# Products of ones on TensorE in six waits of a routed-experts and attention kernel

## What was changed

A function that multiplies a 128 x 128 matrix of ones (bf16) with ones spread over 512 columns into bank 5, and six calls of it, with 6, 14, 22, 14, 12 and 28 products. Nothing reads the products.

```diff
+            def keep_busy(times):
+
+                for _ in range(times):
+                    nc.tensor.matmul(bank[5][:].rearrange("p (n c) -> p n c", c=P), ones16[:],
+                                     ones16[:].unsqueeze(1).to_broadcast([P, 512 // P, P]), start=True, stop=True)
...
+            pe.wait_ge(consts, 4)
+            keep_busy(6)
             pe.wait_ge(ident_set, 2)
             pe.wait_ge(router_in, 16)
             nc.tensor.transpose(router_ps[:, 0:E], router_rows[:], ident[0:E, 0:E]).then_inc(router_T_ps, 1)
...
             transpose_both(NORM_OF_ROUTE[0])
             logits(0)
             pe.wait_ge(consts, 13)
+            keep_busy(14)
             ranks(0)
+            keep_busy(22)
             rows(0)
+            keep_busy(14)
             pe.wait_ge(w2_in, 16 * E // 2)
...
             attend(0)
+            pe.wait_ge(attended[1], 3)
+            keep_busy(12)
             for h in range(2):
                 pe.wait_ge(attended[h], HALF)
             transpose_both(NORM_OF_ROUTE[2])
...
             attend(1)
+            pe.wait_ge(attended[1], HALF + 3)
+            keep_busy(28)
             for h in range(2):
                 pe.wait_ge(attended[h], 2 * HALF)
```

## The program it belongs to

```python
def _L0_attn_ref(x, Qw, Kw, Vw):
    Q = x @ Qw
    K = x @ Kw
    V = x @ Vw
    ...
    scores = jnp.einsum('bqd,bkd->bqk', Q, K) / jnp.sqrt(jnp.asarray(d, x.dtype))
    scores = scores + mask
    attn = jax.nn.softmax(scores, axis=-1)
    return jnp.einsum('bqk,bkd->bqd', attn, V)

def _L0_ffn_ref(x, router_w, w1, w2):
    ...
    probs = jax.nn.softmax(xf @ router_w.T, axis=-1)
    topv, topi = jax.lax.top_k(probs, 2)
    topv = topv / (topv.sum(axis=-1, keepdims=True) + 1e-09)
    cw = (jax.nn.one_hot(topi, e, dtype=xf.dtype) * topv[..., None]).sum(axis=1)
    h = jax.nn.gelu(jnp.einsum('td,edh->teh', xf, w1), approximate=False)
    y = jnp.einsum('teh,ehd->ted', h, w2)
    out = jnp.einsum('te,ted->td', cw, y)
    return out.reshape(b, s, d)
x = x + 0.5 * _L0_ffn_ref(_layernorm(x, axis=-1), L0_ffn_router_w, L0_ffn_w1, L0_ffn_w2)
x = x + _L0_attn_ref(_layernorm(x, axis=-1), L0_attn_Qw, L0_attn_Kw, L0_attn_Vw)
x = x + 0.5 * _L0_ffn_ref(_layernorm(x, axis=-1), L0_ffn_router_w, L0_ffn_w1, L0_ffn_w2)
```

## Where the time went without the edit

| what | value |
|---|---|
| median of 3 runs | 420.96 us (420.66 to 422.45) |
| the profiled execution, its span | 419.4 us, 417.6 us |
| TensorE busy | 277.4 us, 66% |
| VectorE, ScalarE, GpSimd busy | 152.9, 143.9, 159.5 us |
| mean granted clock of TensorE | 0.813 |

### Its profile

How to read it: one execution, slowest core, us unless ns; L and a number is a source line. 1 busy time by engine, 2 the same in 40 slices (tenths; PEclk the granted TensorE clock), 3 DMA queues, 4 the chain that set the end, 5 groups by cost and what they waited for, 6 DMA issues and landing times.

```text
span 417.6 us, 6711 instructions
## 1 busy us (share of the span) xinstructions
PE 277.4 (66%) x1985; PEld 253.8 (61%) x1986; DVE 152.9 (37%) x675; ACT 143.9 (34%) x280; POOL 159.5 (38%) x187
## 2 busy tenths in 40 slices
PE   3227359981299339998375881599737999697830
PEld 2217259981299229985164651589727999597720
DVE  5691015710121003575159751456202232132234
ACT  4212125521154024644133241265214555343320
POOL 4447710067424720006700577000770006566650
PEclk9999559996589658999567766669957999998885
DMA  7913230122185210111200011101212222223124
GB/s 248 322 34 95 52 32 27 40 59 55 39 222 176 58 38 28 38 40 45 57 6 1 2 44 50 46 27 52 76 63 58 72 72 70 61 67 83 41 66 151
DMA packets 34254, 29.33 MB, mean 70 GB/s; under 512 B 4824, under 2 KB 29152, under 8 KB 34224
## 3 DMA queue, kind: packets, MB, share of 16 engines
q1 hardware_dynamic: 29312, 18.65, 14.9%
q0 software_dynamic: 4768, 9.78, 9.5%
q10 hardware_dynamic: 144, 0.52, 0.3%
HBM read 15.68 MB, written 13.26 MB: 69 GB/s over the span
## 4 chain that ended last, share of the span: by engine, by line
PE 52%; issue 16%; another core or an unknown queue 11%; DVE 10%; POOL 3%; DMA 3%; ACT 2%; ACTq 1%; SPq 0%; POOLq 0%; DVEq 0%
PE bank L1073 20%; PE bank L1085 18%; POOL xb_first L476 3%; PE bank L1143 3%; PE bank L1064 2%; PE bank L1123 2%; DVE xs L871 2%; PE bank L1014 1%; PE bank L1030 1%; PE bank L1107 1%; PE bank L1133 1%; ACT w_block L567 1%; DMA y_rows<-final_rows 1%; DVE xa L732 1%
## 5 line engine op out<-in xcount | busy, mean ns | idle before, releaser
L1073 PE MATMUL bank<-xT,w_block 128*128 128x128 f32 x736 | 113.7, 301 | 41.5 <-issue 30.1
L1073 PEld LDWEIGHTS bank<-xT,w_block 128*128 128x128 f32 x736 | 102.9, 214 | 46.6 <-issue 36.0
L1085 PE MATMUL bank<-w_sb,act 128*128 x736 | 106.7, 292 | 17.2 <-issue 11.6
L573 ACT ACTIVATE act<-bank 128x512 f32<-128x512 f32 x92 | 54.9, 597 | 159.8 <-remote 91.0
L1085 PEld LDWEIGHTS bank<-w_sb,act 128*128 128x128 f32 x736 | 98.1, 208 | 19.5 <-issue 19.5
L857 DVE COPY yb<-bank 128x128 f32<-128x128 f32 x92 | 26.6, 290 | 185.8 <-PE bank L1085 96.7
L500 POOL DMA_INDIRECT y_rows<-slots_out,slot_of x48 | 46.0, 959 | 66.1 <-DMA slots_out<-yb 52.0
L476 POOL DMA_INDIRECT xb_first<-xn_rows,row_in x46 | 43.7, 949 | 58.9 <-issue 43.8
L567 ACT COPY w_block<-w_sb 128x512 f32 x92 | 56.4, 613 | 20.4 <-issue 19.0
L511 POOL DMA_INDIRECT final_rows<-yb,row_of x23 | 22.4, 974 | 50.2 <-DVE row_of L847 38.8
L844 DVE COPY xT<-bank 128x128 f32<-128x128 f32 x92 | 26.1, 283 | 17.7 <-remote 10.6
(11 more groups left out here) (124 smaller groups left out, 247.9 us busy)
## 6 DMA issues: line engine op xcount, KB each, us to landing
slots_out<-yb SPq DMA_DIRECT2D x69, 64.0 KB
w_sb<-in_L_ffn_w SPq DMA_DIRECT2D x8, 512.0 KB, 8.5
xb_numbered<-numbered_slots SPq DMA_DIRECT2D x23, 64.5 KB
slots_in<-w_sb SPq DMA_DIRECT2D x4, 368.0 KB
xb_numbered<-slots_in SPq DMA_DIRECT2D x23, 64.0 KB
numbered_slots<-numbered SPq DMA_DIRECT2D x3, 387.0 KB
xs<-in_L_attn_x SPq DMA_DIRECT2D x4, 256.0 KB, 3.6
out<-xs SPq DMA_DIRECT2D x8, 128.0 KB
```

The lines of the kernel that those rows point to most:

```text
L573: nc.scalar.activation(act[k][:], h_ps[(c - 2) % 2][:], ACT.Gelu).then_inc(act_ready, 1)
L1073: mm = nc.tensor.matmul(h_ps[k][:, q * P:(q + 1) * P], w1_block[c2 % UNROLL][:, q * P:(q + 1) * P], xT[c2 % UNROLL][:], start=True, stop=True)
L1085: mm = nc.tensor.matmul(y_ps[k][:, 0:D], act[c3 % UNROLL][:, q * P:(q + 1) * P], w2_sb[:, bass.ds(at + q * D, D)], start=(q == 0), stop=(q ...
```

## A guess before measuring

TensorE was taken to bound the expert stages while its instructions come; beside GpSimd's indirect transfers, the end of the burst sets the time. Sum: 420.96 - 1.3 - 1.0 = 418.7 us, range 411.5 to 424.5.

## On the chip

The edit cost 0.99% of the run time.

| | before | after |
|---|---|---|
| median | 421.66 us (27 runs) | 424.43 us (27 runs) |
| ratio, 95% interval | | 1.0099 [1.0072, 1.0126] |
| profiled execution, span | 419.4 us, 417.6 us | 423.67 us, 421.9 us |
| TensorE busy | 277.4 us | 294.5 us |
| mean granted clock | 0.813 | 0.827 |

The kernel became slower by about 1% by the ratio (0.7% by the medians), though TensorE is busier and its mean clock is higher. The ratios in this document count undisturbed runs alone, so they are not the quotients of the medians beside them.

What follows compares the result with a forecast made beforehand.

Steps and rivals of the forecast that it cites:

- The first products raise the clock: At the start, ahead of the first gather: early products raise the clock, logits save up to 1.5 us; 1.3 us counted.
- 14 products of 0.21 us take 3.0 us: Ahead of the first ranks: 14 products at an estimated 0.21 us each take 3.0 us, fitting the 4.25 us gap.
- 22 products fit in the gap of 6.43 us: Ahead of the rows: 22 products at an estimated 0.21 us each take 4.7 us and fit the 6.43 us gap.
- 12 products behind the first attention: In the wait for centred rows: 2.6 us of products; four projection products take 2.0 instead of 2.75 us; 1.0 us saved.
- 28 products behind the second attention: From 268.5 to about 275 us they hold TensorE past the transposes' 272.5 us start; faster blocks give it back: 0.
- The longer program: Beside GpSimd: more instructions move the places where TensorE's instructions run out, some microseconds either way; sets the range.
- The way to slower: Clock stays low, products cost 0.43 us, rows 4.8 us and second expert stage 8 us late: 434 us; slower given 0.21.

## Looking back

### Why the prediction was wrong

The main cause of the loss is the group of 14 products ahead of the first ranks; it is the one part of the change that is shown to cost time. Run alone it made the kernel slower by a ratio of 1.0055 [1.0025, 1.0084], some 2.3 us of the 4.2 us that the ratio of the whole change, 1.0099, stands for. With 8 products in its place, the other three early groups kept and the two late ones out, the ratio was 1.0003 [0.9969, 1.0038]. TensorE takes its instructions in order, so the ranks wait behind the products although the picks are known. In the traces of the four kernels with the 14 at full length that hold was 0.5, 0.6, 1.7 and 1.9 us: the time from the start of the pick on VectorE (line 765) to the first use of the counts (line 769), less the 1.04 us of before. All routing work behind it, and so the first gather, comes later by it.

Point by point:

- *The first products raise the clock, and the logits save up to 1.5 us; 1.3 us were counted.* Failed. The 16 logits products took 3.42 us after six products as they had before, 214 ns each, against 120 ns at the higher level: the clock was at the lower of its two levels. The Trainium skill, "TensorE: Matmul & The Clock Gate", Part 1, says that a cold engine runs at 1.2 GHz by default until it has been busy; the 214 ns agree with the lower level. In one trace, of the change without the 28 products, the six did raise the clock, but too early: granted clock 0.99 from 5 to 8 us, and 0.50 from 8 us, ahead of the logits at 9.0 us.
- *14 products of 0.21 us take 3.0 us and fit in the wait ahead of the first ranks.* This is the step that cost the time. The size of 0.21 us is right at the higher level only: the 22 products behind took 4.91 us, 0.22 us each. The 14 came at the lower level and took 4.72 to 6.10 us, at 0.43 us each until the clock rose, and the wait was 4.25 us. A step that expects a clock to rise has to be priced at the clock that it starts with. How many of them ran slowly differed between executions: the same 14 took 4.72, 5.19, 6.04 and 6.10 us in the traces of four kernels. The Trainium skill, "TensorE: Matmul & The Clock Gate", Part 1, says too that one kernel has a different number of slow products in each run; these traces agree.
- *22 products fit in the gap of 6.43 us ahead of the rows.* Right: they took 4.91 us, and 1.67 us of the gap were left.
- *12 products behind the first attention bring the projection to the higher clock, 1.0 us saved.* Failed in its mechanism. The products held the clock high through a stretch where TensorE waits for others, and it fell between 228 and 229 us, ahead of the projection, which took 3.78 us in place of 2.75. The 2.75 us were also misread as the price at the lower clock: the granted clock was 0.50 up to 234 us, and 0.98 from 234 to 236 us, so the projection of 232.52 to 235.27 us ran partly at the higher level already; at 0.50 throughout, four products take 3.78 us. With the 12 alone the ratio was 0.9996 [0.9964, 1.0029], so this moved work within the stage and is not shown to cost anything; and the projection took 3.58 to 3.78 us in three kernels without these products too.
- *28 products behind the second attention cost what they give back.* Left open. In the traces the last ranks came 1.0 us later after the end of attention (20.47 in place of 19.46 us), so the faster blocks gave back only a part of what the products held up: the transposes stood 4.4 us later than before, 2.2 us of which were there already at the end of attention. But with these products alone the ratio was 0.9987 [0.9950, 1.0023], which shows no loss.
- *The longer program moves the places where instructions run out, by some microseconds.* Not found: with all 96 products cut to 8 columns, as many instructions, the ratio was 0.9992 [0.9958, 1.0025]. This term had set the range; that 424.43 us still lie in it, just below its upper end of 424.5, is luck.
- *The way to slower: the clock does not rise, and products at 0.43 us hold the rows by 4.8 and the second expert stage by 8 us, 434 us.* The mechanism was the right one and its size too large. It held at the first 14 alone; by the 22 the clock had risen, and the 28 ran at the higher level (6.21 us, 0.22 each).

Not settled: whether the whole change loses more than the 14 alone does, and by what. The intervals overlap (1.0072 to 1.0126 and 1.0025 to 1.0084). In the one trace of the whole change the loss is spread out: against the trace of before it is 0.9 us late at the last gather of the first expert stage, 2.2 us at the end of attention, 3.25 us at the last ranks and 4.3 us at the end. The delays behind the first stage, which would fit the difference, were not seen in the ratios of the two late groups alone.

No gain shows from the work that did become faster. The first blocks ran at the higher clock, 1.06 us for eight products in place of 1.92, but each waits for its gather, and then TensorE's instructions stop coming while GpSimd issues the other gathers: from the first gather to the first products with `w2` behind that stop it was 33.0 us before (25.67 to 58.64) and 33.2 us after (26.34 to 59.51). In the eight other traces it lay between 30.4 and 33.4 us, with early products and without.

### What to carry to other kernels

Work that only keeps an engine awake still stands in that engine's queue: count it at the slowest price that the rows show, 0.43 us and not 0.21, and let it end well before the event that the queue waits for. Then ask what the higher clock would speed up, and whether that work sets any time; here the first blocks wait for transfers. A mean clock that rises (0.813 to 0.827 here, in the slower kernel) says nothing of the time.

### What the runs showed of the hardware that was not expected

- The granted clock in the record read 1.00 from 0 to 40 us, after as before. Yet products of the same form took 214 ns at 9 us and 120 ns at 38 us in the kernel before, and 14 products in a row took 5.19 us after, where 28 later ones took 6.21 us. In the change without the 28 products the record does read 0.50 from 8 to 18 us, where the same 14 took 6.10 us. So a reading of 1.00 at the start is to be checked against the durations.
- The clock rose at different points of the first 14 products, or only behind them: they took 4.72 us in one execution (first four groups only) and 6.10 us in another (all but the 28), with the same program up to there.
- After 24 products in a row the clock stayed high for a further 6 us of lighter work and fell at about 230 us, in the middle of TensorE's wait for the projection's input; after 12 it fell between 228 and 229 us in the whole change, and at about 227 us with the 12 alone.
